# Router logits carried through earlier products as eight extra columns, and a value product moved

## The diff under test

The router is linear, so its logits can be carried through the sums that build the third norm's input. `h1` holds the first norm's rows; multiplying by the standard deviation and by centred router weights gives the logits' share of `x` itself. The value product has 16 extra columns: eight of the value's router columns and eight of `h1`'s own. The self-attention's output product, the residual, the bias row and the cross-attention's output product have eight extra columns each. The logits then lie beside the row, and VectorE multiplies them by the third norm's reciprocal deviation and adds the router's bias. The third norm's `h3`, its transposes, `h3T` and the logits' matmuls are gone. The weights for the extra columns are made in the set-up from the router, value and output weights.

The value product of pair s + 1, which stood behind the cross-attention's queries, is now made for pair s + 2 behind `cross_z`, and its copies stand in ScalarE's order between `zT` and `h2T`. Its two halves lie in banks 3 and 5; bank 5 also takes the first half of `cross_z`, so the second half of the value product waits for the first half of `zT`'s low part.

```diff
+DX = E + D
+VX = P + 2 * E
...
             def first_v(p):
+
+
                 wait(pe, d_x1, p)
                 wait(pe, g_h1T, p + 1)
                 for g in range(G):
+                    if g == 1:
+                        wait(pe, d_z, (p - 2) * HALF + 1)
                     for c in range(HALF):
-                        m = pe.matmul(ps_v[:, g, c * P:(c + 1) * P], h1T_sum[:, c, g], wself[:, 2, c],
-                                      start=True, stop=True)
+                        m = pe.matmul(ps_v[g][:, c * P:c * P + VX], h1T_sum[:, c, g], wvx[:, c],
+                                      start=(c == 0), stop=(c == HALF - 1), skip_group_check=True)
                 m.then_inc(pe_v, 1)
...
             def cross_z(p, slot):
+                wait(pe, d_x1, min(p + 2, NP) if isinstance(p, int) else p + 2)
...
             def cross_out(p):
                 wait(pe, d_z, (p + 1) * HALF)
                 for g in range(G):
-                    m = products(ps_o[:, g], [([z[:, c, g] for z in zT], [w[:, c] for w in wvo]) for c in range(HALF)])
+                    m = products(ps_o[g], [([z[:, c, g] for z in zT], [w[:, c] for w in wvo]) for c in range(HALF)])
                 m.then_inc(pe_o, 1)
-
-            def router_transposes(p):
-                wait(pe, a_h3, p + 1)
-                if live(p + 3):
-                    wait(pe, d_h1T, p + 4)
-                else:
-                    wait(pe, a_qt, min(p + 2, NP) * HALF)
-                for c in range(HALF):
-                    for g in range(G):
-                        m = pe.transpose(ps_T[:, c, g], h3[:, g, c * P:(c + 1) * P], ident[0:T, 0:T])
-                m.then_inc(pe_h3T, 1)
-
-            def router_logits(p):
-                wait(pe, a_h3T, p + 1)
-                if live(p + 2):
-                    wait(pe, a_pT, p + 3)
-                else:
-                    wait(pe, d_base, p + 1)
-                for g in range(G):
-                    for c in range(HALF):
-                        m = pe.matmul(ps_lg[:, g], h3T[:, c, g], wrt[:, c * E:(c + 1) * E],
-                                      start=(c == 0), stop=(c == HALF - 1))
-                m.then_inc(pe_lg, 1)
...
+            def router_mean():
+                pe.wait_ge(l_router, 16)
+                pe.wait_ge(g_const, 3)
+                for e in range(HALF):
+                    m = pe.matmul(ps_mean, avg[:, :], wrt[:, e * E:(e + 1) * E], start=(e == 0), stop=(e == HALF - 1))
+                m.then_inc(pe_mean, 1)
+
+            def router_values():
+
+                pe.wait_ge(d_wrc, 1)
+                pe.wait_ge(l_value, 16)
+                for c in range(HALF):
+                    m = pe.matmul(ps_vr[:, c], wvT[:, c], wrc[:, 1, c], start=True, stop=True)
+                m.then_inc(pe_vr, 1)
+
+            def router_out():
+
+                pe.wait_ge(l_out, 16)
+                for c in range(HALF):
+                    for e in range(HALF):
+                        m = pe.matmul(ps_wor[:, c], wo[:, e, c * P:(c + 1) * P], wrc[:, 0, e],
+                                      start=(e == 0), stop=(e == HALF - 1))
+                m.then_inc(pe_wor, 1)
...
                         pe.wait_ge(d_fold, 2)
-                        pe.wait_ge(a_fold, 3)
-                        pe.wait_ge(d_bvo, 1)
                     cross_queries(s)
-                if live(s + 1):
-                    first_v(s + 1)
...
+                        router_mean()
                         pe.wait_ge(d_self, 1)
                     first_product(s + 2, 0)
                 if live(s):
                     cross_probs_T(s, 1)
                 if live(s + 2):
                     first_product(s + 2, 1)
-                if live(s - 1):
-                    router_transposes(s - 1)
                 if live(s):
                     cross_z(s, k)
-                if live(s - 1):
-                    if isinstance(s, int) and s == 1:
-                        pe.wait_ge(l_router, 16)
-                    if isinstance(s, int) and s == NP:
-                        tile(0, 3, starts)
-                    router_logits(s - 1)
-                    if isinstance(s, int) and s == NP:
-                        tile(0, 4, starts)
-                        tile(0, 5, starts)
+                if isinstance(s, int) and s == NP:
+                    pe.wait_ge(d_x2, NP)
+                    for n in range(3, 6):
+                        tile(0, n, starts)
                 if isinstance(s, int) and s == -1:
+                    pe.wait_ge(d_fold, 1)
+                    pe.wait_ge(a_wor, 1)
                     fold_weights(1)
                     fold_biases()
+                    pe.wait_ge(a_fold, 3)
+                    pe.wait_ge(d_bvo, 1)
+                if isinstance(s, int) and s == -2:
+                    router_values()
+                    pe.wait_ge(l_fold, 16)
+                    fold_weights(0)
+                    router_out()
+                    pe.wait_ge(a_vr, 1)
+                if live(s + 2):
+                    first_v(s + 2)
                 if live(s + 1):
                     cross_transposes(s + 1)
                 if live(s):
                     cross_out(s)
...
+            def values(p, slot):
+
+                wait(act, pe_v, p + 1)
+                wait(act, pe_y, p)
+                wait(act, d_std, p + 1)
+                for g in range(G):
+                    act.activation(v[:, g, E:].rearrange("t (i c) -> t c i", c=HALF), ps_vd[g], ACT.Copy)
+                    act.activation(v[:, g, 0:E], ps_v[g][:, P:P + E], ACT.Copy)
+                    a = act.activation(xs[:, slot, g, 0:E], ps_v[g][:, P + E:P + 2 * E], ACT.Identity,
+                                       scale=std[:, slot, g:g + 1])
+                a.then_inc(a_v, 1)
...
-                    wait(act, pe_v, p + 1)
-                    wait(act, pe_y, p)
-                    for g in range(G):
-                        a = act.activation(v[:, g].rearrange("t (i c) -> t c i", c=HALF),
-                                           ps_v[:, g].rearrange("t (c i) -> t c i", c=HALF), ACT.Copy)
-                    a.then_inc(a_v, 1)
...
-                    p = s - 1
-                    if g == 0 and live(p):
-                        norm(p, 2, 1 - k, h3, lambda g: row[:, 1 - k, g, 0:D], a_h3, pe_h3T)
...
-                p = s - 1
-                if live(p):
-                    evacuate(h3T[:, :, :, :], ps_T, pe_h3T, p + 1, pe_lg, p, a_h3T)
                 p = s + 1
                 if live(p):
-                    norm(p, 1, 1 - k, h2, lambda g: x1[:, 1 - k, g], a_h2, pe_h2T)
+                    norm(p, 1, 1 - k, h2, lambda g: x1[:, 1 - k, g, E:], a_h2, pe_h2T)
...
                     for c in range(HALF):
                         evacuate(zT[0][:, c], ps_z[c], pe_z, p * HALF + c + 1, pe_o, p, a_z)
...
+                if live(s + 2):
+                    values(s + 2, k)
                 p = s + 1
                 if live(p):
                     evacuate(h2T[0][:, :, :, :], ps_T, pe_h2T, p + 1, pe_qt, p * HALF, a_h2T)
...
+            def deviation(p, slot):
+                wait(dve, g_rs[0], p + 1)
+                wait(dve, a_v, p - 1)
+                dve.reciprocal(std[:, slot], rs[0, slot][:, :]).then_inc(d_std, 1)
...
-                    a = dve.scalar_tensor_tensor(out=row[:, slot, g, 0:D], in0=ps_o[:, g], scalar=rix[:, g:g + 1],
+                    a = dve.scalar_tensor_tensor(out=rowx[:, slot, g, 0:DX], in0=ps_o[g], scalar=rix[:, g:g + 1],
                                                  in1=x1b[:, slot, g], op0=ALU.mult, op1=ALU.add)
                 a.then_inc(d_x2, 1)
...
-            def router_bias(p):
-                wait(dve, pe_lg, p + 1)
-                dve.tensor_tensor(lg[:, :, :], ps_lg,
-                                  wrt[0:T, HALF * E:].rearrange("t (g e) -> t g e", g=G), ALU.add).then_inc(d_lg, 1)
+            def router_bias(p, slot):
+                wait(dve, g_rs[2], p + 1)
+                for g in range(G):
+                    a = dve.scalar_tensor_tensor(out=lg[:, g], in0=rowx[:, slot, g, 0:E],
+                                                 scalar=row[:, slot, g, C_RSTD:C_RSTD + 1],
+                                                 in1=wrt[0:T, (2 * HALF + g) * E:(2 * HALF + g + 1) * E],
+                                                 op0=ALU.mult, op1=ALU.add)
+                a.then_inc(d_lg, 1)
...
+                if live(s + 2):
+                    deviation(s + 2, k)
```

More of the change, by code:

```diff
@@ L91, in build @@
         ones = sb("ones", [T, T], BF16)
-        wself = sb("wself", [P, 3, HALF, P])
+        wself = sb("wself", [P, 2, HALF, P])
         wqk_self = split("wqk_self", [P, 2, HALF, P])
-        wfold = sb("wfold", [P, 4, HALF, D])
-        bfold = sb("bfold", [P, HALF + HALF * T + D])
+        wval = sb("wval", [P, HALF, VX + P])
+        wvx = wval[:, :, 0:VX]
+        wvT = wval[:, :, VX:]
+        wfold = sb("wfold", [P, 3, HALF, D])
```

(100 more changed lines are left out.)

103 lines of the change are left out of this document (57 added, 46 removed).

## The program it belongs to

```python
def _layernorm(x, axis=-1, eps=1e-05):
    m = jnp.mean(x, axis=axis, keepdims=True)
    v = jnp.var(x, axis=axis, keepdims=True)
    return (x - m) / jnp.sqrt(v + eps)
...
        v = jnp.einsum('btvh,vdh->btdh', xh, w_v).reshape(Bx, Tx, Dx)
...
        y = jnp.einsum('bqt,btd->bqd', attn, v)
        return y
...
        ctx = jnp.einsum('bqk,bkd->bqd', probs, vp)
        return jnp.einsum('bqd,ed->bqe', ctx, Wo) + bo
...
        logits = xt @ router_w.T + router_b
        probs = jax.nn.softmax(logits, axis=-1)
        idx = jnp.argmax(logits, axis=-1)
        w = jnp.take_along_axis(probs, idx[:, None], axis=1)[:, 0]
        y_all = jnp.einsum('td,efd->tef', xt, expert_w) + expert_b
        y = jnp.take_along_axis(y_all, idx[:, None, None], axis=1)[:, 0]
        out = (y * w[:, None]).reshape(Bb, Ss, D)
        return out
    x = x + _L0_attn_ref(_layernorm(x, axis=-1), L0_attn_w_q, L0_attn_w_k, L0_attn_w_v)
    x = x + _L0_xattn_ref(ctx_1024, ctx_1024, _layernorm(x, axis=-1), L0_xattn_Wk, L0_xattn_Wv, L0_xattn_bv, L0_xattn_Wq, L0_xattn_bq, L0_xattn_Wo, L0_xattn_bo)
    x = x + _L0_ffn_ref(_layernorm(x, axis=-1), L0_ffn_router_w, L0_ffn_router_b, L0_ffn_expert_w, L0_ffn_expert_b)
```

## Baseline

| what | value |
|---|---|
| time, median of 3 executions (lowest, highest) | 338.82 us (336.73, 339.88) |
| span of the profiled execution, first to last instruction | 334.8 us |
| time of that execution | none is recorded apart from its span |
| TensorE matmul (PE) busy | 297.3 us, 89% of the span |
| TensorE weight load (PEld) busy | 259.4 us, 77% |
| VectorE (DVE) busy | 230.2 us, 69% |
| ScalarE (ACT) busy | 195.8 us, 58% |
| GpSimd (POOL) busy | 219.6 us, 66% |
| PE busy from 60 to 240 us, in stretches of 30 us | 29.63 to 29.85 us each |
| POOL busy in the same stretches | 22.10 to 22.31 us each |
| mean granted TensorE clock | 0.979 of full speed; 1.00 up to 270 us |

### Profiler output for the unedited kernel

The page is one execution under the profiler, slowest core; times in us unless marked ns, Lnnn a source line. Parts: engine busy times, 40 slices in busy tenths (PEclk is TensorE's granted clock), DMA queues, the critical chain, the costliest instruction groups (busy, mean ns, idle before and its releaser), DMA issues.

```text
span 334.8 us, 8196 instructions
## 1 busy us (share of the span) xinstructions
PE 297.3 (89%) x2174; PEld 259.4 (77%) x2175; DVE 230.2 (69%) x837; ACT 195.8 (58%) x556; POOL 219.6 (66%) x414
## 2 busy tenths in 40 slices
PE   0679999999999999999999999999999879698960
PEld 0667879898989889898989898898978657576750
DVE  2446758686878777686868787776775658777770
ACT  2145566748575666667485756666664548276630
POOL 2339466686957777686968677786934427677772
PEclk9999999999999999999999999999999989899995
DMA  7606793443525151533425251515230045466620
GB/s 263 276 1 215 243 421 108 166 135 124 189 79 200 55 186 55 186 80 161 147 108 199 78 190 55 189 56 188 71 146 28 30 111 159 131 198 208 204 89 16
DMA packets 15862, 48.08 MB, mean 144 GB/s; under 512 B 2535, under 2 KB 10855, under 8 KB 13408
## 3 DMA queue, kind: packets, MB, share of 16 engines
q1 hardware_dynamic: 12192, 38.47, 33.3%
q0 software_dynamic: 3504, 8.96, 8.1%
q10 hardware_dynamic: 144, 0.39, 0.3%
HBM read 38.86 MB, written 9.38 MB: 144 GB/s over the span
## 4 chain that ended last, share of the span: by engine, by line
PE 31%; POOL 21%; issue 19%; DVE 15%; ACT 5%; DMA 4%; POOLq 1%; DVEq 1%; SPq 1%; ACTq 0%
PE bank L340 10%; PE bank L503 7%; POOL routed_rows L1094 5%; POOL rs L1059 3%; POOL h1T_sum L1124 3%; PE bank L411 3%; ACT h L603 3%; DVE st L731 3%; POOL row L1059 3%; PE bank L369 2%; POOL nmean L1057 2%; POOL ve L1056 2%; DVE zT_low L750 2%; PE bank L494 2%; DVE row L809 2%
## 5 line engine op out<-in xcount | busy, mean ns | idle before, releaser
L411 PE MATMUL bank<-cx,qt 128*112 128x375 f32 x128 | 45.6, 479 | 0.0
L427 PE MATMUL bank<-xpT,cx 128*128 128x112 f32 x384 | 45.5, 275 | 0.0
L1094 POOL DMA_INDIRECT routed_rows<-row,pos x32 | 32.2, 1005 | 20.1 <-POOL pos L1088 14.2
L1056 POOL TENSOR_SCALAR ve<-mv 112x2 f32<-112x2 f32 x48 | 10.8, 226 | 51.6 <-DVE mv L739 49.4
L427 PEld LDWEIGHTS bank<-xpT,cx 128*128 128x128 f32 x384 | 44.1, 192 | 0.0
L1109 POOL DMA_INDIRECT out<-eo,eid x35 | 34.9, 998 | 12.0 <-issue 7.0
L503 PE MATMUL bank<-wexp,ehT 128*128 x140 | 38.9, 404 | 0.4 <-ACT ehT L629 0.3
L603 ACT ACTIVATE h<-xs,nm,rs 112x256 f32<-112x256 f32 x32 | 17.5, 594 | 25.7 <-POOL nm L1061 25.7
L603 ACT ACTIVATE h<-x,nm,rs 112x256 f32<-112x256 f32 x32 | 17.5, 593 | 25.0 <-POOL nm L1061 25.0
L503 PEld LDWEIGHTS bank<-wexp,ehT 128*128 128x128 f32 x140 | 25.5, 203 | 3.7 <-issue 1.2
L411 PEld LDWEIGHTS bank<-cx,qt 128*112 128x112 f32 x128 | 20.6, 180 | 9.4 <-ACT qt L658 0.3
(11 more groups left out here) (154 smaller groups left out, 925.2 us busy)
## 6 DMA issues: line engine op xcount, KB each, us to landing
cx<-in_ctxs SPq DMA_DIRECT2D x16, 1518.0 KB, 6.4
er_rows<-routed_rows SPq DMA_DIRECT2D x35, 130.0 KB, 2.2
xs<-in_x SPq DMA_DIRECT2D x16, 224.0 KB, 2.6
wexp<-in_w_expert SPq DMA_DIRECT2D x1, 2048.0 KB, 7.7
routed_rows<-padt POOLq DMA_DIRECT2D x2, 520.0 KB, 5.6
wfold<-in_w_fold SPq DMA_DIRECT2D x1, 1024.0 KB, 7.9
bexp<-in_b_expert SPq DMA_DIRECT2D x1, 1024.0 KB, 10.1
cst<-in_consts SPq DMA_DIRECT2D x1, 724.0 KB, 5.5
```

The lines of the kernel that those rows point to most:

```text
L411: m = pe.matmul(ps_xs[g], qt[:, c, g], cx[:, slot, g, NAT + c * S:NAT + (c + 1) * S], start=(c == 0), stop=(c == HALF - 1))
L427: m = pe.matmul(ps_z[c][:, g], cx[:, slot, g, n * D + c * P:n * D + (c + 1) * P], xpT[:, g, n], start=(n == 0), stop=(n == ST - 1))
L1094: pool.indirect_dma_start(out=scratch, out_offset=bass.IndirectOffsetOnAxis(ap=pos[:, slot, g:g + 1].bitcast(U32), axis=0), in_=row[:, slo ...
```

## Expected

The prediction took a ring of dependencies through VectorE, GpSimd and ScalarE, as long as the 15.3 us step, to bound the kernel beside nearly gapless TensorE. Sum: 338.8 + 8 + 1 - 2.8 = 345 us, range 333 to 352 (8 in 10).

## Timing with the edit

New time over old: 1.0325, so slower.

The changed kernel takes 350.19 us (median of 4 executions, 348.06 to 353.54) against 338.38 us of the kernel before on the same chip (336.73 to 339.88). The ratio is 1.0325, with a 95% interval of 1.0277 to 1.0373. The profiled execution's span is 348.3 us, against 334.8 us before.

What follows compares the result with a forecast made beforehand.

Steps and rivals of the forecast that it cites:

- the step's ring: Loop step: output product, residual and third norm's sums, GpSimd's powers and scatters, ScalarE's h2 and zT, output product again; 15.3 us.
- A ring through GpSimd lasts as long as a step, so TensorE's saved work is worth nothing: Loop steps: none of the 1.1 us removed from TensorE per step is in the ring, so TensorE idles instead.
- If TensorE's work had set the step: Rival for the loop steps: 0.9 us gained in each of 14, about 325 us; faster by over 1% given 0.2.
- without a free stretch: GpSimd's part of each step: third norm's powers, two scatters, h1T_sum and second norm's powers follow without idle time.
- The output product starts 0.6 us later, from the half value product and the transposes behind the first `zT_low`: Each loop step: half a value product (1.04 us / 2) and h2 transposes (0.58 us) delay it; about +8 us over 13.
- the value's copies ahead of `h2T`: ScalarE's order in each step: these copies can hold the next residual back as far as the output product, 0.6 us.
- The longer set-up costs about 1 us: Set-up before the loop: its greater length adds about 1 us once.
- The end gives back 2 to 3 us: End of the kernel: no h3 chain before the last tiles, about 2 to 3 us less, 2.8 in the sum.
- The sum: Whole kernel: 338.8 us before, plus 8 for steps, plus 1 for set-up, minus 2.8 at the end, gives 345.

## Review

### Why the prediction was right

The forecast was 345 us (333 to 352), slower, against 350.19 us measured. Its mechanism held, and the main cause is now shown: in every step the second half of the moved value product waited for the cross-attention's `zT_low`, because both used PSUM bank 5, and everything that closes the step's ring stood behind it. With `cross_z`'s first half put into bank 6 and this wait dropped, and nothing else changed, the steps fell from 15.90 to 15.34 us (15.30 before the change), and the ratio to the kernel before from 1.0325 to 1.0138 (341.89 against 336.48 us on the same chip). The other half of the loss is the set-up, where pair 0's output product came 7.3 us later, and here the forecast was much too small.

Point by point:

- **"A ring through GpSimd lasts as long as a step, so TensorE's saved work is worth nothing": right.** With the value product put back and the extra columns kept, TensorE had 28.07 us of work in 30 us instead of 29.79, and the steps were 15.42 us, not shorter than the 15.30 us before. The free time became waits of 9.1 us for h2 and 5.0 us for `zT_low` over 14 steps. If TensorE's work had set the step, it would have been 28.07 / 30 x 15.42 = 14.4 us. With the second norm's powers put ahead of `h1T_sum` on GpSimd in the changed kernel, h2 came 0.35 us sooner behind the third norm's powers, and the steps fell from 15.90 to 15.57 us with the same work on TensorE. One detail was not as said: GpSimd is not "without a free stretch" in the ring. In one step of the kernel before (154.97 to 163.09 us) it stands idle for 0.95 us ahead of the first scatter and for 0.30 us ahead of the second.
- **"The output product starts 0.6 us later, from the half value product and the transposes behind the first `zT_low`": right.** The stretch from h2 to the output product grew from 2.11 to 2.71 us, and was 2.11 us again without the wait. The residual also came later behind the output product, 2.18 instead of 1.90 us. The forecast had this as up to 0.6 us from the value's copies ahead of `h2T`; the timeline fits that, and it stayed 2.18 us without the wait for bank 5, but no run took the copies away alone. The stretch up to the third norm's powers gave 0.24 us back, and that from there to h2 0.14 us. Twelve steps cost 7.1 us; the forecast had 8 for thirteen.
- **"The longer set-up costs about 1 us": the term that was mis-sized. It measured 7.3 us.** The forecast looked at the added matmuls and not at the chain. Ten matmuls of that size added to the kernel before cost 0.98 us alone, so that part was right. TensorE's timelines divide the 7.34 us:
  - 3.67 us from pair 1's query and key products to pair 0's h2 transposes, mostly the move. Pair 1's value product stands ahead of the transposes and waits 1.91 us for the folded bias row, with which it shares bank 5; its six copies then stand ahead of `h2T`. This stretch was 7.20 us in the changed kernel, 6.21 with `cross_z`'s first half in bank 6, and 3.92 with pair 1's value product put back as well, against 3.53 before and 3.93 with the ten matmuls alone.
  - 1.26 us in the twelve query and key products of pair 1, which took 2.70 us instead of 1.44. That is the clock: over 25 to 30 us the granted clock was 0.73 of full speed, against 1.00 in the kernel before (it changed between 0.50 and 1.00 within the stretch).
  - 1.96 us before the transposes of pair 0's `p`. The ten matmuls alone gave 0.97; pair 0's value product now stands ahead of its scores, 1.05 us of TensorE. But four kernels with the same order of work up to there differed by 2.64 us in this stretch (22.96 to 25.60 us), by when TensorE's products came up to full speed, so its parts can't be told apart from one execution each.
  - 0.45 us behind.
- **"The end gives back 2 to 3 us": mostly wrong.** The stretch between the output products of pairs 13 and 15 is 0.95 us shorter, and from the last one to the end nothing changed (66.0 and 65.9 us), although the transposes of `h3` and the logits' products, 0.39 and 0.70 us of the chain in the kernel before, are gone. The timelines offer a reason: in both kernels the last pair's logits stand behind the results of four expert tiles in VectorE's order. In the changed kernel they could have been made from 287.96 us and were made at 293.89 us. No run changed that order.
- **The sum.** 7.34 + 0.03 + 7.14 - 0.95 - 0.06 = 13.5 us in the spans; the medians differ by 11.8 us. The forecast had 1 + 8 - 2.8 = 6.2. That the range held the time is in part luck: its upper end was wide enough for a set-up term wrong by 6 us, and no term in the sum stood for it.

Two pages of the Trainium skill bear on this. "PSUM — Partial Sum Buffer", in "PSUM bank collisions raise a hardware error", has it that no two of TensorE, VectorE and ScalarE may access one bank in the same 32 partitions at once, whichever columns they touch; that is why the kernel orders the value product behind `zT_low` at all, although the two lie in different columns of bank 5. No run here lets them collide. The traces show what the order costs, 1.42 us of waiting in the step shown, and that another bank removes it. "TensorE: Matmul & The Clock Gate", in "What's actually happening", gives TensorE's clock two levels, 1.2 and 2.4 GHz. The traces agree: in the kernel with `cross_z` in bank 6 and pair 1's value product put back, the granted clock was 0.50 over 25 to 27 us, where one 224-column product starts 0.21 us after the one before it (25.64 to 25.85 us); in the kernel before at full speed the same product starts after 0.11 us (23.39 to 23.50 us; 1.00 over 20 to 30 us).

What stays open: with `cross_z` in bank 6 and pair 1's value product put back, the set-up still costs 3.57 us. The ten matmuls give 0.98 of it, and 1.26 (2.70 - 1.44) is read from the timeline as the clock. Of the other 1.3 us, 1.1 lie before the transposes of `p`, where the place of pair 0's value product and the start of full speed were not parted. No run took the last two away one at a time. The kernel with the whole move undone had neither the new place nor the slow group, and its first output product was as late (46.84 against 46.68 us), since the products ahead of `p` ran at half speed for longer.

### What to carry to other kernels

When an engine is 99% busy, look whether a ring of dependencies through the others is just as long: then work taken off the engine turns into idle time, and a move that puts anything between the ring's members costs about its length in every step (here 0.60 us in the ring, 0.56 us in the step). A wait that guards a shared PSUM bank couples two products that have no data in common; before moving one behind the other, list who else uses its bank at that time. And price a set-up by the chain to the first step, with every in-order queue it passes, not by the work added; and compare two set-ups stretch by stretch, since the part up to `p` differed by 2.64 us here between kernels with the same order of work there.

### What the runs showed of the hardware

In the set-up of four kernels TensorE made a group of twelve products at half speed (0.41 to 0.42 us for nearly every one instead of 0.27), some 2.2 us after the end of a wait for `p`: the wait was 2.12 us in the changed kernel and in the two with `cross_z` in bank 6, and 1.68 us in the one with the powers first. The products between the wait and the group began at full speed. In the other three the group ran at full speed: the wait there was 1.55 us (the kernel before) and 0.80 us (ten more matmuls), and the one with the value product put back had none. The group took 1.26 us more at half speed. The kernels differ in more than this wait, and no run changed it alone, so that it brought the lower clock is not shown. In the changed kernel the lower clock came once more behind its wait of 1.91 us for the bias row: the granted clock was 0.70 over 35 to 40 us, and pair 1's scores took 1.70 us instead of 1.01.

In the first 23 us all kernels have products that take 0.41 us although the granted clock of those stretches reads 1.00. There only the durations tell the clock. They also tell when full speed began, and that differed from one profiled execution to the next: the eight 112-column products of pair 0's scores took 0.95 us from 19.89 us on in the changed kernel, and 1.70 us from 22.22 us on in the one with the powers first, with the same order of work up to there.
